# x and ctx by rows turned on the chip, and the first read made already turned

### Which function is being tuned?

```python
x = x + tanh(g_xattn[0]) * read0(layernorm(x), ctx, mask)        # softmax(x ctx^T / 16) ctx, masked
x = x + tanh(g_ffn[0])   * moe0(layernorm(x))    # 8 experts, 256 -> 1024 -> 256, gelu, top 2
x = x + tanh(g_xattn[1]) * read1(layernorm(x), ctx)              # sigmoid scores
x = x + tanh(g_ffn[1])   * moe1(layernorm(x))    # 64 experts, 256 -> 176 -> 256, silu, top 6, and a shared one
...
def layernorm(x):   # without gain or bias
    m, v = mean(x), var(x)
    return (x - m) / sqrt(v + 1e-5)
```

### What does the change do?

The pack no longer holds `x` and `ctx` by rows. It comes in two transfers, both on SyncE's queue, instead of two there and one on ScalarE's. TensorE turns `x_in_t` and `ctx_t` by products with the identity. The read of the first layer is made twice: turned, added to the centred turned x in `ps_up`, and by rows, added to x by rows in `ps_o[1]`. For this the turned probabilities are multiplied by each row's gain (`probs_g`), the gain being spread by a turn on TensorE. The first gate multiplies by `xr_t`, ahead of the second `up`, and takes the deviation in `shift0`. Cut to its core:

```diff
-            sp.dma_start(packed[:, CTX:GATE1], pack[:, CTX:GATE1]).then_inc(third_in, 16)
+            sp.dma_start(packed[:, CTX_T:GATE1], pack[:, CTX_T:GATE1]).then_inc(second_in, 16)
...
-            act.dma_start(packed[:, CTX_T:CTX], pack[:, CTX_T:CTX]).then_inc(second_in, 16)
...
-                    if v == 0 and c == 1:
+                    if v == 0 and c == 2:
                         spread_deviation(1)
...
-            keep_warm(WARM_SCORE0)
+            for k in range(KD):
+                m = nc.tensor.matmul(ps_o[1][:, k * P:(k + 1) * P], x_in_t[:, k, :], ident[:], start=k == 0,
+                                     stop=k == KD - 1)
+            m.then_inc(rows_turned, 1)
...
+            for k in range(KD):
+                m = nc.tensor.matmul(ps_a[:, k * P:(k + 1) * P], ctx_t[:, k, :], ident[:], start=k == 0,
+                                     stop=k == KD - 1)
+            m.then_inc(ctx_turned, 1)
+
+            for k in range(KD):
+                nc.tensor.matmul(ps_up[k][:, 0:S], ident[:], xc_t[:, k, :], start=True, stop=False)
+
+            pe.wait_ge(var_ready, 1)
+            for k in range(KD):
+                nc.tensor.matmul(ps_o[1][:, k * P:(k + 1) * P], x_in_t[:, k, :], ident[:], start=k == 0, stop=False)
             keep_warm(WARM_SOFTMAX0)
             pe.wait_ge(probs_ready, 1)
-            nc.tensor.transpose(ps_b[:, 0:S], probs[:], ident[:]).then_inc(probs_turned, 1)
-            pe.wait_ge(probs_t_ready, 1)
+            nc.tensor.transpose(ps_b[:, 0:S], probs[:, 0:S], ident[:]).then_inc(probs_turned, 1)
+            pe.wait_ge(gain_ready, 1)
+            pe.wait_ge(ctx_low_ready, 1)
+            nc.tensor.transpose(ps_m[:, 0:S], row_gain[:].broadcast_to([P, P]), ident[:]).then_inc(gain_spread, 1)
+            pe.wait_ge(probs_g_ready, 1)
             pe.wait_ge(ctx_c_ready, 1)
             for k in range(KD):
-                nc.tensor.matmul((ps_o[1], ps_a)[k][:, 0:P], probs_t[:], ctx_c[:, k * P:(k + 1) * P], start=True,
-                                 stop=True).then_inc(read0_done, 1)
-            nc.tensor.matmul(ps_m[:, 0:1], probs_t[:], ctx_low[:], start=True, stop=True).then_inc(read0_mean, 1)
-            for k in range(KD):
-                pe.wait_ge(x_ready, k + 1)
-                nc.tensor.transpose(ps_up[k][:, 0:S], xn[:, k * P:(k + 1) * P], ident[:]).then_inc(x_turned, 1)
+                nc.tensor.matmul(ps_up[k][:, 0:S], ctx_c[:, k * P:(k + 1) * P], probs_g[:], start=False, stop=True
+                                 ).then_inc(x_turned, 1)
+            pe.wait_ge(ctx_rows_ready, 1)
+            nc.tensor.matmul(ps_o[1][:, 0:D], probs_g[:], ctx_rows[:], start=False, stop=True).then_inc(read0_done, 1)
             up(0)
+            gate(0)
             up(1)
-            gate(0)
...
+            act.wait_ge(ctx_turned, 1)
+            nc.scalar.activation(ctx_c[:], ps_a[:, 0:D], ACT.Identity, bias=ctx_low[:]).then_inc(ctx_c_ready, 1)
             act.wait_ge(max_ready, 1)
...
-            nc.scalar.preload_act_table(ACT.Gelu_apprx_tanh)
             for k in range(KD):
                 act.wait_ge(x_turned, k + 1)
                 nc.scalar.activation(xr_t[:, k, :], ps_up[k][:, 0:S], ACT.Copy).then_inc(x_kept, 1)
+            nc.scalar.preload_act_table(ACT.Gelu_apprx_tanh)
...
+            dve.wait_ge(rows_turned, 1)
+            statistics(ps_o[1][:, 0:D])
             dve.wait_ge(second_in, 16)
-            statistics(xs)
...
-            nc.vector.tensor_tensor(row_gain[:], row_inv[:], row_gate[:], ALU.mult)
+            nc.vector.tensor_tensor(row_gain[:], row_inv[:], row_gate[:], ALU.mult).then_inc(gain_ready, 1)
-            for k in range(KD):
-                half = slice(k * P, (k + 1) * P)
-                dve.wait_ge(read0_done, k + 1)
-                nc.vector.scalar_tensor_tensor(xn[:, half], (ps_o[1], ps_a)[k][:, 0:P], row_gain[:], xn[:, half],
-                                               ALU.mult, ALU.add).then_inc(x_ready, 1)
-            dve.wait_ge(x_ready, KD)
-            statistics(xn[:])
...
+            dve.wait_ge(probs_t_ready, 1)
+            dve.wait_ge(gain_spread, 1)
+            nc.vector.tensor_tensor(probs_g[:], probs_t[:], ps_m[:, 0:S], ALU.mult).then_inc(probs_g_ready, 1)
+            dve.wait_ge(read0_done, 1)
+            statistics(ps_o[1][:, 0:D])
+            count_in(nc.vector.tensor_copy(xs, ps_o[1][:, 0:D]))
...
-            "pack": np.concatenate([by_feature(x.T), by_feature(ctx.T), x, mask, on_all(gains), ctx,
+            "pack": np.concatenate([by_feature(x.T), by_feature(ctx.T), mask, on_all(gains),
```

More of the change, by code:

```diff
@@ L40 @@
 PAIR_SLOTS, SPLIT_SLOTS, HID_SLOTS = 12, 6, 3
-X_T, CTX_T, X, MASK = 0, D, 2 * D, 3 * D
+X_T, CTX_T, MASK = 0, D, 2 * D
 GAINS = MASK + S // 4
-CTX = GAINS + 4
-GATE0 = CTX + D
+GATE0 = GAINS + 4
 GATE_B = GATE0 + KD * E0
@@ L50 @@
 PACK = GATE1 + KD * E1
-WARM_START, WARM_SCORE0, WARM_SOFTMAX0, WARM_NORM2 = 8, 2, 5, 2
+WARM_START, WARM_SOFTMAX0, WARM_NORM2 = 8, 1, 2
 ROUTE_STEP, TURN_STEP, B2_STEP = 1, 4, 6
@@ L97, in flamingo_kernel @@
         x_in_t = packed[:, X_T:CTX_T].rearrange("p (k s) -> p k s", k=KD)
-        ctx_t = packed[:, CTX_T:X].rearrange("p (k m) -> p k m", k=KD)
+        ctx_t = packed[:, CTX_T:MASK].rearrange("p (k m) -> p k m", k=KD)
         mask_sb = packed[:, MASK:GAINS].bitcast(U8)
         ctx_tg = sb("ctx_tg", [P, KD, S])
-        ctx_sb = packed[:, CTX:GATE0]
+        ctx_rows = sb("ctx_rows", [P, D])
         gate_sb = [packed[:, GATE0:GATE_B].rearrange("p (k e) -> p k e", k=KD),
@@ L104, in flamingo_kernel @@
         gate_b = packed[:, GATE_B:B1]
-        gains = packed[:, GAINS:CTX]
+        gains = packed[:, GAINS:GATE0]
         b2_sb = sb("b2_sb", [E0, D])
-        xs = packed[:, X:MASK]
+        x_rows = sb("x_rows", [P, D])
+        xs = x_rows[:]
         xn = sb("xn", [P, D])
@@ L128, in flamingo_kernel @@
         mean_var = sb("mean_var", [P, 2])
-        mean0 = sb("mean0", [P, 1])
         rstd = sb("rstd", [P, 1])
-        masked = sb("masked", [P, S])
+        masked = sb("masked", [P, S + 1])
         zeros = nc.const_aps.tensor(0.0, (P, P), F32)
-        probs = sb("probs", [P, S])
+        probs = sb("probs", [P, S + 1])
         probs_t = sb("probs_t", [P, S])
+        probs_g = sb("probs_g", [P, S])
         score_scale = sb("score_scale", [P, 1])
-        minus_scale = sb("minus_scale", [P, 1])
         row_max = sb("row_max", [P, 1])
@@ L142, in flamingo_kernel @@
         row_gate = sb("row_gate", [P, 1])
-        minus_mean = sb("minus_mean", [P, 1])
         score1 = sb("score1", [P, KD, D])
@@ L175, in flamingo_kernel @@
         ps_turn = [ps_a, ps_b]
-        first_in, second_in, third_in, gate1_in, b2_in, sh_up_in, sh_down_in, stored = (
-            sem(n) for n in ("first_in", "second_in", "third_in", "gate1_in", "b2_in", "sh_up_in", "sh_down_in", "stored"))
+        first_in, second_in, gate1_in, b2_in, sh_up_in, sh_down_in, stored = (
+            sem(n) for n in ("first_in", "second_in", "gate1_in", "b2_in", "sh_up_in", "sh_down_in", "stored"))
         first_up_in = sem("first_up_in")
@@ L184, in flamingo_kernel @@
         xn_ready = [sem(f"xn_ready{k}") for k in range(KD)]
-        x_ready, x_turned, x_kept, mean_spread, rstd_spread = (
-            sem(n) for n in ("x_ready", "x_turned", "x_kept", "mean_spread", "rstd_spread"))
+        rows_turned, ctx_turned, ctx_rows_ready, gain_ready, gain_spread, probs_g_ready = (
+            sem(n) for n in ("rows_turned", "ctx_turned", "ctx_rows_ready", "gain_ready", "gain_spread", "probs_g_ready"))
+        x_turned, x_kept, mean_spread, rstd_spread = (
+            sem(n) for n in ("x_turned", "x_kept", "mean_spread", "rstd_spread"))
         x_low_ready, gate_ready, act_scaled = (
             sem(n) for n in ("x_low_ready", "gate_ready", "act_scaled"))
[L189 to L192, removed]
+        ctx_mean_done, ctx_low_ready, ctx_c_ready, normal_ready = (
+            sem(n) for n in ("ctx_mean_done", "ctx_low_ready", "ctx_c_ready", "normal_ready"))
+        score0_done, max_ready, scale_ready, probs_ready, probs_turned, probs_t_ready, read0_done = (
+            sem(n) for n in ("score0_done", "max_ready", "scale_ready", "probs_ready", "probs_turned", "probs_t_ready", "read0_done"))
         score1_done, score1_ready, read1_done = (sem(n) for n in ("score1_done", "score1_ready", "read1_done"))
@@ L252, in _ @@
             pool.wait_ge(rstd_ready, 1)
-            pool.tensor_scalar(minus_scale[:], rstd[:], -float(D) ** -0.5, None, ALU.mult).then_inc(scales_ready, 1)
-            pool.tensor_scalar(score_scale[:], rstd[:], float(D) ** -0.5, None, ALU.mult).then_inc(scales_ready, 1)
+            pool.tensor_scalar(score_scale[:], rstd[:], float(D) ** -0.5, None, ALU.mult).then_inc(scale_ready, 1)
             root(1)
@@ L363, in gate @@
                 for k in range(KD):
-                    m = nc.tensor.matmul(dst, (xt, xc_t)[layer][:, k, :], gate_sb[layer][:, k, :], start=k == 0,
```

(46 more changed lines are left out.)

### What does the profiler show before the change?

The page is one execution under the profiler, slowest core; times in us unless marked ns, Lnnn a source line. Parts: engine busy times, 40 slices in busy tenths (PEclk is TensorE's granted clock), DMA queues, the critical chain, the costliest instruction groups (busy, mean ns, idle before and its releaser), DMA issues.

```text
span 169.0 us, 2929 instructions; the slowest of 8 cores (148.7 to 169.0 us)
## 1 busy us (share of the span) xinstructions
PE 163.9 (97%) x1107; PEld 157.2 (93%) x1107; DVE 111.8 (66%) x199; ACT 91.9 (54%) x169; POOL 5.3 (3%) x16
## 2 busy tenths in 40 slices
PE   8979999999999999989999999999999999999993
PEld 8869999899999999969999999999999999999993
DVE  0568986587667676665799565566666655666643
ACT  3177645638665444917587444566654456665230
POOL 2211200000000000010000000000000000000000
PEclk9999888888888888888888888888888888888888
DMA  5999999999999999999999999999996000000000
GB/s 137 229 287 330 326 332 333 345 332 339 337 337 347 292 347 347 330 332 345 337 328 330 332 330 312 335 341 332 345 341 220 16 4 0 0 0 0 4 0 31
DMA packets 6653, 42.00 MB, mean 248 GB/s; under 512 B 744, under 2 KB 1264, under 8 KB 1904
## 3 DMA queue, kind: packets, MB, share of 16 engines
q1 hardware_dynamic: 6480, 41.53, 74.9%
q10 hardware_dynamic: 160, 0.29, 0.5%
HBM read 41.69 MB, written 0.13 MB: 247 GB/s over the span
## 4 chain that ended last, share of the span: by engine, by line
PE 89%; DMA 8%; SPq 1%; DVE 1%; issue 0%; DVEq 0%
PE ps_up L297 46%; PE ps_o L334 14%; DMA weights_sb<-in_w_pairs 8%; PE ps_o L336 7%; PE ps_o L323 5%; PE ps_o L325 5%; PE ps_o L324 5%; PE ps_up L309 2%; PE ps_up L357 1%; PE ps_m L437 1%; PE ps_m L414 0%; PE ps_a L407 0%; PE ps_o L431 0%; PE ps_up L265 0%; PE ps_up L416 0%; PE ps_a L424 0%
## 5 line engine op out<-in xcount | busy, mean ns | idle before, releaser
L297 PE MATMUL ps_up<-xt,weights_sb 128*128 128x128 f32 x592 | 84.9, 307 | 0.1
L297 PEld LDWEIGHTS ps_up<-xt,weights_sb 128*128 128x128 f32 x592 | 81.6, 222 | 1.1 <-DMA weights_sb<-in_w_pairs 0.2
L592 DVE TENSOR_TENSOR split<-weights_sb,split 128x1024 fp32r<-128x1024 f32 x38 | 46.2, 1218 | 0.0
L466 ACT ACTIVATE split<-weights_sb 128x1024 fp32r<-128x1024 f32 x38 | 40.1, 1060 | 1.0 <-DMA weights_sb<-in_w_pairs 1.0
L334 PE MATMUL ps_o<-split,hid_hi 128*128 128x512 f32 x84 | 35.9, 458 | 0.0
L662 DVE TENSOR_TENSOR hid<-act_sb,comb_t 128x512 f32<-128x512 f32 x21 | 14.5, 691 | 23.7 <-ACT act_sb L499 23.7
L499 ACT ACTIVATE act_sb<-ps_up 128x512 f32<-128x512 f32 x21 | 12.5, 595 | 30.4 <-PE ps_up L297 30.4
L488 ACT ACTIVATE hid<-ps_up,packed 128x128 f32<-128x128 f32 x60 | 17.1, 368 | 21.8 <-PE ps_up L297 21.8
L602 DVE TENSOR_TENSOR hid_lo<-hid,hid_hi 128x512 fp32r<-128x512 f32 (+1 forms) x38 | 26.0, 684 | 0.7 <-ACT hid_hi L476 0.2
L336 PE MATMUL ps_o<-split,hid_lo 128*128 128x256 f32 x84 | 25.4, 302 | 0.0
L323 PE MATMUL ps_o<-split,hid_hi 128*128 128x256 f32 x68 | 22.0, 324 | 0.0
(11 more groups left out here) (149 smaller groups left out, 85.8 us busy)
## 6 DMA issues: line engine op xcount, KB each, us to landing
weights_sb<-in_w_pairs SPq DMA_DIRECT2D x37, 1024.0 KB, 28.3
sh_up_sb<-in_w_sh_up SPq DMA_DIRECT2D x1, 768.0 KB, 30.5
weights_sb<-in_w_first SPq DMA_DIRECT2D x1, 512.0 KB, 7.0
weights_sb<-in_w_last SPq DMA_DIRECT2D x1, 512.0 KB, 12.1
sh_down_sb<-in_w_sh_down SPq DMA_DIRECT2D x1, 384.0 KB, 28.5
packed<-in_pack ACTq DMA_DIRECT2D x1, 274.0 KB, 3.7
packed<-in_pack SPq DMA_DIRECT2D x1, 172.0 KB, 5.1
packed<-in_pack SPq DMA_DIRECT2D x1, 128.0 KB, 3.4
```

What stands on the lines that cost most here:

```text
L297: m = nc.tensor.matmul(dst[:, c * S:(c + 1) * S], up_of(v)[:, k, c * P:(c + 1) * P], (xr_t if v == 0 else xt)[:, k, :], start=k == 0, stop ...
L466: nc.scalar.activation(split[:, v % SPLIT_SLOTS, 0, :], down_of(v), ACT.Copy).then_inc(w_hi, 1)
L592: nc.vector.tensor_tensor(split[:, slot, 1, :], down_of(v), split[:, slot, 0, :].bitcast(F32), ALU.subtract).then_inc(w_lo, 1)
```

### How fast was the old version?

| what | before |
|---|---|
| time, median of 2 runs | 171.24 us (170.6 to 171.88) |
| the profiled execution's own time | 170.92 us |
| its span, slowest core (core 0) | 169.0 us |
| spans of cores 0 to 7, us | 169.0, 168.6, 149.4, 152.7, 149.1, 149.6, 148.7, 150.2 |
| mean granted clock of cores 0 to 7 | 0.83, 0.83, 0.999, 0.966, 0.999, 0.997, 1.0, 0.998 |
| TensorE matmul busy | 163.9 us, 97% |
| VectorE, ScalarE, GpSimd busy | 66%, 54%, 3% |
| HBM read | 41.69 MB, 247 GB/s over the span |
| chain that ended last | TensorE 89%, DMA 8% |

### Did it help?

Faster: a run takes 11.4% less time than it did.

| | kernel before | changed kernel |
|---|---|---|
| time, median | 171.31 us (170.6 to 171.88, 10 runs) | 151.91 us (151.05 to 152.86, 11 runs) |
| ratio | | 0.8864, 95% interval 0.8811 to 0.8916 |
| spans of the profiled executions, cores 0 to 7, us | 169.0, 168.6, 149.4, 152.7, 149.1, 149.6, 148.7, 150.2 | 148.9, 148.3, 149.1, 149.2, 148.6, 148.9, 149.2, 148.8 |
| mean granted clock, cores 0 and 1 | 0.83, 0.83 | 1.0, 1.0 |

On cores 2, 4, 5 and 6 the spans of the kernel before are 148.7 to 149.6 us, where the changed kernel has 148.6 to 149.2. What is gone are the long spans, above all those of cores 0 and 1. The time is the slowest core's, so two of eight cores set it. The ratio is therefore one between unlike executions: the kernel before with two cores at 0.83 of the clock against the changed kernel with all at 1.0.

The account below looks back on a forecast made before the run. It took the slowest core's TensorE matmul chain, busy 97% of the span, as the bound; head +0.3 and weights' wait -0.15 gave about +0.15 us, so 171.4 us, range 169.8 to 172.6.

Parts of the forecast that it names:

- TensorE's unbroken work: Slowest core's matmul chain after the opening stretch, TensorE busy 97% of the span; only moving its start was to count.
- The first up product: In the head, after the read by rows: start at about 11.3 instead of 11.05 us.
- The exponential: In the attention head: expected 0.2 us later because the centred ctx (0.49 us) moves ahead of it.
- The statistics: In the head: wait for the read by rows and end near 12.1 instead of 11.16 us.
- all this stays hidden: Later statistics should stay hidden, with the deviation's spread one chunk later and the gate ahead of the second up product.
- the sum: Head +0.3 us and wait for weights -0.15 us, giving about +0.15 us for the kernel.
- +0.3 for the head: The exchanged work in the attention head was to cost 0.3 us.
- every later matmul inherits the delay: Strongest way to slower: later statistics hold up the second up product a full microsecond, inherited by later matmuls: about 172.5 us.
- the wait for the second pair of weights: Before the third up product: 0.15 us waited, gained because weights land an estimated 0.8 us earlier.

Follow-up runs that it names:

- the first comparison: The changed kernel timed beside the kernel before: medians 151.91 us (11 runs) and 171.31 us (10 runs), ratio 0.8864.
- The new order: Kernel before with first gate ahead of second up product and deviation spread one chunk later: 150.9 us, ratio 1.0014; again, 4 of 12 at 169.94 to 170.75 us.
- Data for zeros in the fillers: Kernel before with seven filler products of zeros replaced by products of x, results not used: 150.84 us, ratio 1.0004 to the kernel before.
- the old order: Changed kernel with deviation spread after the second chunk and first gate behind the second up product again: 151.03 us, ratio 1.0002 to the kernel before.

### Why was the prediction wrong?

**What made the measured difference.** The main cause is TensorE's granted clock on two cores, not the work that the diff moves. In the first comparison the kernel before ran with cores 0 and 1 at 0.81 from about 15.5 us on, and they needed 169.0 and 168.6 us where cores 2, 4, 5 and 6 of the same execution needed 148.7 to 149.6. The changed kernel ran with all cores at 1.0. Beside the changed kernel in a later comparison, with the clock up, the kernel before took 150.9 us and the changed one 150.51, a ratio of 0.9975 (0.9956 to 0.9994); and one execution of the changed kernel took 171.38 us when four of its cores fell to 0.82 to 0.86. So both times, 151 and 171 us, belong to both kernels.

**The step that failed.** The prediction took the slowest core's chain and held that the change counts only by how far it moves the start of TensorE's unbroken work. That took the pace of that work, 0.83 of the clock, for a fixed property of the kernel. The spans of before said otherwise: six cores ran the same program 16 to 20 us sooner at 0.966 to 1.0. The matmul time was 163.9 us on the slowest core and is 142.7 after: the pace weighed 21.2 us, the head 0.4. The range had no place for a time at which cores 0 and 1 run like the other six.

**The head's work.** Its size was forecast well for core 0. The first up product was to move from 11.05 to about 11.3 us, and started at 11.13. The exponential was to be 0.2 us later, and came 0.12 us later (8.13). The statistics were to end near 12.1 us, and ended at 12.00. That all this stays hidden held only in part: TensorE's weight loads waited 0.23 us for the deviation, and the first down product started 0.4 us later than on core 2 of the kernel before, where the sum had +0.3 for the head. But one core does not stand for eight: the first down product started between 16.84 and 17.88 us in the changed kernel, and between 17.08 and 21.97 in the kernel before.

**That every later matmul inherits the delay.** On cores that kept the full clock it was not passed on one to one, in the kernel before already: the first down product of cores 5 and 7 came 1.65 and 2.33 us after that of core 2, and they ended 0.2 and 0.8 us after it. The chain of core 2 passes through the weights' loads for 22% of the span, that of cores 5 and 7 through transfers for 3%. We read this as a punctual head waiting for weights later on; no run tested it.

**The transfers.** They were held to be worth 0.15 us, the wait for the second pair of weights. This term looked at one core. On core 3 of the kernel before, the first 128 KB landed 5.0 us after their issue instead of 3.4 on core 0; TensorE waited 1.58 us, its clock went to 0.50, and the core ended 3.3 us after core 2. The late landing alone cost less: on core 7 the 128 KB took 5.2 us, TensorE waited 1.55 us, kept its pace, and the core ended 0.8 us after core 2. In the changed kernel these 128 KB land within 2.0 to 3.0 us on every profiled core. With the old transfers put back and nothing else they took 2.9 to 4.7 us again, and the kernel 150.92 to 154.9 us, the kernel before beside it 150.65 to 155.82; the changed kernel was not timed on that chip. Whether the smaller pack or the single queue brings the 128 KB in sooner was not separated: no run of the kernel before had all its transfers on SyncE's queue.

**What the head does to the clock.** The sum had no term for it. With the old head (the kernel before, also with only the gate's order changed or with products of x for the fillers of zeros) 70 of 1002 cores that had not fallen had a mean clock of 0.989, with the new head 1 of 316. In every such trace of the old head the clock was at 0.50 for some us between 10 and 16 us. Where both heads ran with the old transfers it was 18 of 88 cores against 0 of 48. So this goes with the head and not with the transfers; which part of the new head does it was not tested.

**What is left like with like.** The gain is 0.25% in one comparison (0.9975) and 0.5% (0.9948, 0.9906 to 0.999) in another. In the first of these the mean span of a core is 148.36 us for both kernels, leaving out the one execution with a fall, and that of the slowest of the eight 149.13 before and 148.72 after. So the changed kernel gains nothing on the mean core; single late cores became rarer. Late landings and the lost clock in the head both make such cores; their shares were not measured.

**What stays open.** Why cores fall to 0.81. The new order in the kernel before did not prevent it (4 of 12 executions fell). Data for zeros in the fillers, the old order and the old transfers met only comparisons in which the kernel before fell in 2 of 21 executions or in none of 11, so they say nothing. In all, the kernel before fell in 23 of 113 executions and the changed kernel in 1 of 35, but in bunches: 10 of 10, then 2 of 21, then 0 of 36 and 11 of 17 on one and the same chip. A whole bunch may be one draw, so six comparisons can't say whether the changed kernel falls less readily. Falling by pairs of neighbouring cores, which the kernel before showed in the first profile and in the 11 of 17 (one of these with both pairs of a die, one with three pairs), was not seen with the changed kernel in 35 executions; its one fall took all four cores of a die, like both of the 2 in 21.

### What carries over to other kernels?

Where one program runs on all cores, read the spans and granted clocks of all cores before the slowest core's chain: if some cores end 16 to 20 us sooner on the same work, the time hangs on the clock, and a change timed across such executions may seem to gain 11% where it gains a quarter of a per cent. Time both kernels again beside each other before explaining a ratio that the diff's rows can't carry. And look at the landing time of the first transfer on every core, not on the slowest one alone: the same 128 KB took 2.8 to 5.2 us on the eight cores of one execution.

### What was not expected of the hardware?

- A granted clock of 0.81 (1.95 GHz), neither 1.2 nor 2.4 GHz, taken up at about 15.5 us in two cores of a die and kept to the end, while the other two cores of that die ran the same matmuls at 1.0 (spans 169.0, 168.6 against 149.4 and 152.7 us; the last one had a slow head). The Trainium skill, page "TensorE: Matmul & The Clock Gate", section "Seeing it yourself", tells of a peak-current limiter that takes a die to 13/16 of the clock, 1.95 GHz, once three of its cores run dense matmuls. This case's level agrees (0.81). Its reach agrees only in part: in 10 of 17 executions of one comparison a pair of cores fell while the other pair of its die kept the full clock, and all four cores of a die fell in 2 of 21 and 1 of 12 executions of others. The same section advises to budget 1.95 GHz for dense work on all cores; here all eight cores ran at 0.997 to 1.0 for 148.3 to 149.2 us in the profiled execution of the changed kernel, and no core fell in 90 of 113 executions of the kernel before and 34 of 35 of the changed one, so the measurement decides against it for this kernel.
- The falling comes in bunches: on one chip 0 of 36 executions of the kernel before in one comparison and 11 of 17 in the next.
- A wait of TensorE for its first operands on core 3, with 0.42 us busy in the 2 us from 4 us on, was followed by the clock at 0.50 from between 7 and 8 us through 16 us, although TensorE was busy 7.52 of the 8 us from 8 us on. Core 7 of the same execution, with 0.52 us busy in the same 2 us, was not slowed: its passes took 0.136 us from 9.65 us on.
- A slow stretch can be missing from the record of the clock: core 7 of another execution has 1.00 from 8 to 16 us, while its passes took 0.248 us, the pace of core 3 at 0.50.
- With the old head 70 of 1002 cores had a mean clock of 0.989; in all six of them with a kept profile the clock was at 0.50 for some us between 10 and 16 us. With the new head it was 1 of 316, and that one not in the head.
